# Attention probabilities: scores and transposes on TensorE's row halves, two heads at a time

**Trace summary.** The page is one execution under the profiler, slowest core; times in us unless marked ns, Lnnn a source line. Parts: engine busy times, 40 slices in busy tenths (PEclk is TensorE's granted clock), DMA queues, the critical chain, the costliest instruction groups (busy, mean ns, idle before and its releaser), DMA issues. The chain is left out here.

```text
span 2003.1 us, 24749 instructions
## 1 busy us (share of the span) xinstructions
PE 1677.2 (84%) x7972; PEld 827.1 (41%) x7973; DVE 1147.1 (57%) x2343; ACT 755.4 (38%) x1443; POOL 173.4 (9%) x204
## 2 busy tenths in 40 slices
PE   5365429997679997278979988999979999999999
PEld 3233314443346664123433433444434444444444
DVE  6889873433542221387777787878866333333332
ACT  3223341101443332167757767777743101111100
POOL 2234335000000001010010010000000000000000
PEclk8665659999889999589989999999989999999999
DMA  7355245001652223678988997988850000100001
GB/s 244 114 165 196 90 150 230 1 1 43 229 173 83 83 83 104 216 160 166 176 152 159 177 183 151 165 160 162 159 163 22 22 22 22 43 1 0 1 27 58
DMA packets 371714, 227.97 MB, mean 114 GB/s; under 512 B 301984, under 2 KB 320672, under 8 KB 370080
## 3 DMA queue, kind: packets, MB, share of 16 engines
q1 hardware_dynamic: 361184, 197.35, 40.7%
q0 software_dynamic: 6720, 22.03, 3.4%
q10 hardware_dynamic: 3712, 7.34, 1.1%
HBM read 89.01 MB, written 42.21 MB: 66 GB/s over the span
## 5 line engine op out<-in xcount | busy, mean ns | idle before, releaser
L1197 ACT ACTIVATE f_silu<-f_psG 128x512 f32<-128x512 f32 x88 | 52.5, 597 | 552.9 <-PE f_psU L155 552.9
L1246 DVE SCALAR_TENSOR_TENSOR f_silu<-f_psU,f_silu 128x512 f32<-128x512 f32 x88 | 60.9, 692 | 310.5 <-ACT f_silu L1197 310.5
L1625 ACT ACTIVATE pn<-p,rinv 128x512 f16<-128x512 f32 x256 | 183.0, 715 | 88.9 <-DVE rinv L1690 88.9
L1700 DVE TENSOR_REDUCE nmx<-psS 128x1 f32<-128x512 f32 x256 | 174.8, 683 | 65.3 <-PE psS L1582 64.9
L1631 ACT ACTIVATE p<-psS,nmx 128x512 f32<-128x512 f32 x256 | 174.7, 682 | 77.2 <-DVE nmx L1700 77.0
L1695 DVE SCALAR_TENSOR_TENSOR pn<-p,rinv,pn 128x512 f16<-128x512 f32 x256 | 190.7, 745 | 15.4 <-ACT pn L1625 15.4
L1550 PE MATMUL psC<-pT,kvs 128*128 128x512 f16 x256 | 98.9, 386 | 50.7 <-DVE cx L1735 50.7
L155 PE MATMUL f_psD<-f_w,f_hT 128*128 128x512 f16 x352 | 133.5, 379 | 0.0
L154 PE MATMUL f_psD<-f_w,f_hT 128*128 128x512 f16 x352 | 133.5, 379 | 0.0
L153 PE MATMUL f_psD<-f_w,f_hT 128*128 128x512 f16 x352 | 133.5, 379 | 0.0
L1231 DVE SCALAR_TENSOR_TENSOR x<-f_psD,x 128x512 f32<-128x512 f32 x96 | 65.2, 689 | 97.3 <-PE f_psD L155 97.3
(11 more groups left out here) (288 smaller groups left out, 3388.2 us busy)
## 6 DMA issues: line engine op xcount, KB each, us to landing
e_raw<-in_w_e SPq DMA_DIRECT2D x24, 768.0 KB, 4.7
KK<-k_pair SPq DMA_DIRECT2D x128, 128.0 KB, 2.5
f_raw<-in_w SPq DMA_DIRECT2D x12, 1024.0 KB, 5.1
expert_inputs<-zeros SPq DMA_DIRECT2D x8, 1280.0 KB, 7.9
e_x<-expert_inputs SPq DMA_DIRECT2D x39, 256.0 KB, 2.7
expert_outputs<-e_y SPq DMA_DIRECT2D x39, 256.0 KB, 2.0
Q<-q_pair SPq DMA_DIRECT2D x128, 64.0 KB, 2.0
f_raw<-in_w_s SPq DMA_DIRECT2D x6, 768.0 KB, 6.2
```

Of the source, the lines that this page charges most:

```text
L1625: nc.scalar.activation(pn[slot][:, 0, :], p32[t][:, :], ACT.Copy, scale=rinv[:, t:t + 1]).then_inc(s_phi, 1)
L1700: nc.vector.tensor_reduce(nmx[:, st:st + 1], psS[st % 2][:, :], AX.X, ALU.max, negate=True).then_inc(s_max, 1)
```

**Old kernel.**

| what | value |
|---|---|
| median of 3 runs | 2006.3 us (2004.19 to 2006.54) |
| profiled execution, its time | 2005.19 us |
| its span, first to last instruction | 2003.1 us |
| TensorE matmul busy | 1677.2 us (84%) |
| VectorE busy | 1147.1 us (57%) |
| ScalarE busy | 755.4 us (38%) |
| GpSimd busy | 173.4 us (9%) |
| mean granted TensorE clock | 0.907 of full speed |

**Reference program.**

```python
q_hk = (hidden_q @ Wq.T).reshape(b, s, H, K)
q_big = jnp.einsum('bshk,hkq->bshq', q_hk, w_kc_q)
...
kv_rope = kv_c * cos[None] + _rotate_half(kv_c) * sin[None]
q_r = jnp.einsum('bshq,hqr->bhsr', q_big, W_qr)          # r: 64 a head
k_r = jnp.einsum('bld,hdr->bhlr', kv_rope, W_kr)
scores = jnp.einsum('bhsr,bhlr->bhsl', q_r, k_r)
attn = jax.nn.softmax(scores, axis=-1)
ctx_c = jnp.einsum('bhsl,bld->bhsd', attn, kv_rope)
ctx_lat = jnp.einsum('bhsd,hkd->bshk', ctx_c, w_kc_kv)
out = ctx_lat.reshape(b, s, H * K) @ Wo.T
```

**Change tried.** The re-layout of queries and keys by DMA falls away. A score tile is now three matmuls over 64 rows for each of two heads, the first head on rows 0 to 63 of TensorE and the second on rows 64 to 127, written to two banks of one PSUM tile (psS, one buffer). One operation takes both heads' maxima. The exponentials stay one a head; GpSimd multiplies them by the inverse sums, in fp32. TensorE transposes the result in fp32, each 128x128 block as two pieces of 64 rows, into one PSUM tile (psT, one buffer); ScalarE copies the high half of both heads out of it in one operation of 1024 elements, and VectorE the low half in another. The output is summed in PSUM over four heads at a time, not 16, and added to x four times as often. The rows of the next batch are transposed by TensorE too. Shown are the lines taken out that matter, then those put in; queries(), keys() and context() keep their arithmetic.

```diff
-            def lay_keys(p):
-                sp.wait_ge(s_klo, p + 1)
-                upto(sp, s_S, NT * (2 * p - 2))
-                for e in range(2):
-                    for half in range(2):
-                        sp.dma_start(KK[(2 * p + e) % 4][half * R:(half + 1) * R, :, :],
-                                     kt[e * R:(e + 1) * R, :, :]).then_inc(s_KK, 16)
-            def lay_queries(p):
-                sp.wait_ge(s_qlo, p + 1)
-                upto(sp, s_S, NT * (2 * p - 2))
-                for e in range(2):
-                    for hl in range(2):
-                        sp.dma_start(Q[(2 * p + e) % 4][hl * R:(hl + 1) * R, :],
-                                     qt[e * R:(e + 1) * R, hl, :]).then_inc(s_QQ, 16)
...
-                    sp.dma_start_transpose(pT[G % 3][:, :, :, t * P:(t + 1) * P].rearrange("p h l s -> p (h l) s"),
-                                           pn[slot][:, :, :].rearrange("p h l -> p (h l)")).then_inc(s_T[G % 2], 16)
...
-                        q = Q[G % 4][:, st * P:(st + 1) * P]
-                        nc.tensor.matmul(psS[st % 2][:, :], q, KK[G % 4][:, 0, :], start=True, stop=False)
-                        nc.tensor.matmul(psS[st % 2][:, :], q, KK[G % 4][:, 1, :], start=False, stop=True).then_inc(s_S, 1)
...
-                nc.scalar.activation(pn[slot][:, 0, :], p32[t][:, :], ACT.Copy, scale=rinv[:, t:t + 1]).then_inc(s_phi, 1)
...
-            def low(G, t):
-                slot = G % 2 * NT + t
-                v.wait_ge(s_phi, NT * G + t + 1)
-                nc.vector.scalar_tensor_tensor(pn[slot][:, 1, :], p32[t][:, :], rinv[:, t:t + 1], pn[slot][:, 0, :],
-                                               ALU.mult, ALU.subtract).then_inc(s_pn, 1)
...
-            def take(G, t):
-                b = G // H
-                v.wait_ge(s_out, NT * G + t + 1)
-                xs = keep.x[:, 4 * b + t, :]
-                nc.vector.scalar_tensor_tensor(xs, psO[t][:, :], 1.0 / SC, xs, ALU.mult, ALU.add).then_inc(s_acc, 1)
...
+        Q = [sc.sb(f"Q{i}", [P, 2, S], FP16) for i in range(2)]
+        K = [sc.sb(f"K{i}", [P, 2, S], FP16) for i in range(2)]
+        p32 = [[sc.sb(f"p32_{i}_{h}", [P, S]) for h in range(2)] for i in range(2)]
+        pT = [sc.sb(f"pT{i}", [P, 2, 2, NT, S], FP16) for i in range(2)]
+        cx = [sc.sb(f"cx{c}", [P, 2, S], FP16) for c in range(CX)]
+        nmx, rsum, rinv = (sc.sb(n, [P, 2, 2]) for n in ("nmx", "rsum", "rinv"))
+        psO = [sc.ps(f"psO{i}") for i in range(2)]
+        psT = sc.ps("psT", (P, 2, 512))
+        psS = sc.ps("psS", (P, 2, 512))
...
+        def turned_to(n, hl):
+            t = n % NT
+            return pT[n // NT % 2][:, hl, :, :, t * P:(t + 1) * P].rearrange("p h l (q s) -> p q (h l) s", q=2)
+        turned_from = psT[:, :, :].rearrange("p q (m s) -> p q m s", m=2 * NT)
+        def unit(p, t):
+            i = 2 * (p - 3) + t // 3
+            if not 0 <= i < NT * NH // 4 or t == 0:
+                return None
+            return (i, *((0, 3), (3, 4), (0, 4))[t - 1])
+        STEPS = range(NP + 4)
+        ADD = [[(0, 0), (0, 3), (1, 2), (2, 1)], [(0, 1), (1, 0), (1, 3), (2, 2)]]
+        STATS = [(0, 2), (1, 1), (2, 0), (2, 3)]
+        NORMED = [(3, 1), (4, 1), (5, 1), (6, 1)]
+        MOVED = [(3, 2), (4, 2), (5, 2), (6, 2)]
...
+            for p in range(NP):
+                for t in range(NT):
+                    n = NT * p + t
+                    pool.wait_ge(s_r, n + 1)
+                    for h in range(2):
+                        nc.gpsimd.tensor_scalar(p32[n % 2][h][:, :], p32[n % 2][h][:, :], rinv[:, n % 2, h:h + 1],
+                                                1.0, ALU.mult, ALU.mult).then_inc(s_norm, 1)
...
+            def scores(p, t):
+                for i, j in ((0, 0), (0, 1), (1, 0)):
+                    for h in range(2):
+                        rows = slice(h * R, (h + 1) * R)
+                        last = nc.tensor.matmul(psS[:, h, :], Q[p % 2][rows, i, t * P:(t + 1) * P],
+                                                K[p % 2][rows, j, :], start=(i, j) == (0, 0), stop=(i, j) == (1, 0))
+                        if (i, j) == (1, 0):
+                            last.then_inc(s_S, 1)
+            def turned(n):
+                for h in range(2):
+                    pe.wait_ge(s_norm, 2 * n + h + 1)
+                upto(pe, s_tlo, n)
+                for h in range(2):
+                    for l in range(NT):
+                        for part in range(2):
+                            rows = slice(part * R, (part + 1) * R)
+                            last = nc.tensor.transpose(
+                                psT[:, part, (h * NT + l) * R:(h * NT + l + 1) * R],
+                                p32[n % 2][h][rows, l * P:(l + 1) * P], keep.ident[rows, part * R:(part + 1) * R])
+                            if (h, l) == (1, NT - 1):
+                                last.then_inc(s_tp, 1)
+            def context(p, h):
+                b = p // HP
+                pe.wait_ge(s_tlo, NT * (p + 1))
+                upto(pe, s_clo, 2 * p + h)
+                split_matmuls(nc, psC[:, :], [(lambda hl, l=l: keep.kvs[:, B + b, hl, l * P:(l + 1) * P],
+                                               lambda hl, l=l: pT[p % 2][:, hl, h, l, :])
+                                              for l in range(NT)]).then_inc(s_ctx, 1)
+            def project(i, first, end):
+                g, t = i // NT, i % NT
+                if first == 0:
+                    pe.wait_ge(s_clo, 4 * g + 4)
+                    upto(pe, s_acc, i - 1)
+                for k in range(first, end):
+                    head = 4 * g + k
+                    cs = lambda hl: cx[head % CX][:, hl, t * P:(t + 1) * P]
+                    ws = lambda hl: keep.wvo[:, head % H, hl, :]
+                    nc.tensor.matmul(psO[t % 2][:, :], cs(0), ws(0), start=k == 0, stop=False)
+                    nc.tensor.matmul(psO[t % 2][:, :], cs(0), ws(1), start=False, stop=False)
+                    last = nc.tensor.matmul(psO[t % 2][:, :], cs(1), ws(0), start=False, stop=k == 3)
+                if end == 4:
+                    last.then_inc(s_out, 1)
+            for p in STEPS:
+                for t in range(NT):
+                    n = NT * p + t
+                    if real(n):
+                        if t == 0:
+                            pe.wait_ge(s_klo, p + 1)
+                            pe.wait_ge(s_qlo, p + 1)
+                        upto(pe, s_exp, 2 * n)
+                        scores(p, t)
+                    if t == 0 and 0 <= p - 2 < NP:
+                        context(p - 2, 1)
+                    if t == 1 and p + 1 < NP:
+                        queries(p + 1, 4, 12)
+                    if t == 2 and 0 <= p - 1 < NP:
+                        context(p - 1, 0)
+                    if t == 3 and p + 2 < NP:
+                        pe.wait_ge(s_qlo, p + 2)
+                        if at := coming(p, t - 1, MOVED):
+                            pe.wait_ge(s_xlo, NT * at[0] + at[1] + 1)
+                        keys(p + 2)
+                    if u := unit(p, t):
+                        if p == 3 and t == 1:
+                            pe.wait_ge(s_wvo, 16)
+                        project(*u)
+                    if at := coming(p, t, MOVED):
+                        pe.wait_ge(s_xn, NT * at[0] + at[1] + 1)
+                        pe.wait_ge(s_qlo, p + 2)
+                        for c in range(KD):
+                            last = nc.tensor.transpose(psQK[:, c * P:(c + 1) * P], xn[:, c * P:(c + 1) * P],
+                                                       keep.ident[:, :])
+                        last.then_inc(s_xt, 1)
+                    if real(n - 1):
+                        turned(n - 1)
+                    if t == 0 and p + 1 < NP:
+                        if p == 0:
+                            pe.wait_ge(s_wqc, 16)
+                        if (p + 1) % HP == 0:
+                            pe.wait_ge(s_xlo, NT * ((p + 1) // HP))
+                        if p == HP - 2:
+                            pe.wait_ge(s_kvs, 32 * (B - 1))
+                        pe.wait_ge(s_klo, p + 2)
+                        queries(p + 1, 0, 4)
...
+            def high(n):
+                a.wait_ge(s_tp, 2 * n + 2)
+                if n % NT == 0:
+                    upto(a, s_ctx, 2 * (n // NT - 2) + 2)
+                nc.scalar.activation(turned_to(n, 0), turned_from, ACT.Copy).then_inc(s_thi, 1)
+            def exponentials(n, h):
+                i = n % 2
+                a.wait_ge(s_max, n + 1)
+                upto(a, s_r, n - 1)
+                upto(a, s_tp, 2 * (n - 2) + 2)
+                nc.scalar.activation(p32[i][h][:, :], psS[:, h, :], ACT.Exp, bias=nmx[:, i, h:h + 1],
+                                     accum_out=rsum[:, i, h:h + 1]).then_inc(s_exp, 1)
+            def context(p, h):
+                c = 2 * p + h
+                a.wait_ge(s_ctx, c + 1)
```

(197 more changed lines are left out.)

115 lines of the change are left out of this document (7 added, 108 removed).

**Predicted.** TensorE's work, 20.5 us a pair of heads, was taken as the bound; with waits on VectorE's loop near 19 us, 20.9 us. That is 0.65 us more for each of 32 pairs, about 21 us: 2027 us, range 1965 to 2090.

**After the run.** The kernel now needs 1.0% more time.

The changed kernel takes 2025.85 us (median of 4 runs, 2024.94 to 2027.75) against 2006.21 us. The ratio is 1.0101, 95% interval 1.0084 to 1.0119: slower by about 20 us. The profiled execution has a span of 2023.7 us against 2003.1.

The account below looks back on a forecast made before the run.

Parts of the forecast that it names:

- TensorE's sum: Attention, TensorE's work per pair of heads after the change: 20.5 us against 17.6 before, 24.3 if only the scores overlap.
- The transposes and the slot: TensorE, per pair: 64 fp32 half transposes cost 3.8 us if two halves overlap, 7.6 if not; a matmul slot 0.223 us.
- Scores side by side: TensorE, per pair: scores go from 16 slots to 24 half-height ones, costing 12, or 2.7 us, if halves run side by side.
- The pace before: Attention in the old kernel: 79 maxima in 200 us make 2.53 us a score tile, 20.25 us a pair of heads.
- Waits between two tight loops: Attention: loops near 19 us (VectorE's) and 20.5 us (TensorE) feed each other and leave waits, so a pair takes 20.9 us.
- the loop of maxima, exponentials and inverses: One score buffer: 3.35 us a step, nothing overlapped; with VectorE's other operations 17.5 us a pair, about 19 with combine work.
- The strongest contrary case: TensorE: a pair of half transposes costs half as much; sum 18.6 us, pair 19.3, kernel 1975 us; faster given 0.35.

**Why the prediction was right, and where its terms were off.**

The attention is 32 pairs of heads, eight to each of four batches. A slot is 0.215 us, the distance from one full-height matmul (128 rows) of 512 columns to the next. A quiet pair is one in the last batch, where no rows of a next batch are prepared.

**Main cause, shown: TensorE got more work than it lost, and past the first four pairs it sets the pace after the change.** In the last batch it is busy 39.00 of 39.00 us, and a quiet pair takes 19.39 us against 17.92. With 2.57 us of TensorE work added to each pair (both heads' scores on the same rows) the pair grew by 2.57 us and the kernel to 2104.4 us. With 56 of a pair's 64 half transposes left out the quiet pair fell to 17.65 us and the kernel to 1987.8. With VectorE's low halves cut from 1.214 to 0.281 us the quiet pair stayed at 19.39 us (2022.4 us in all, against 2025.9). Before, a pair was 79 slots of TensorE work, 17.0 us, and in most of the rest TensorE waited. So its work rose by about 2.4 us a pair, 76 us in 32 pairs, and its listed waits in the stage fell from 70.6 to 23.1 us, 47.5 less. By this estimate 28 us are left; the stage from the first maximum to the next stage's start got 26 us longer.

**The forecast of about 21 us more (2027 us) came out: 2025.9 us.** It named TensorE's sum as the bound, and that held. That it lies within 2 us of the time is luck: it had 20.9 us a pair after and 20.25 before, where the means were 19.74 and 19.23, and it left out the start and the end. Two errors cancelled, a sum too large and a pace before too slow: had only the sum been right, 19.39 us against 20.25 would have read as faster.

**The transposes and the slot, mis-sized.** The forecast put the 64 half transposes at 3.8 us a pair if halves overlap, from 0.119 us a whole one. The run with most of them left out gives 0.031 us each, 2.0 us. It also put a slot at 0.223 us instead of 0.215, 0.6 us too much on 75 slots. But there is a cost that the sum did not have. 63 full-height slots (13.6 us), 12 slots of scores (2.6) and 2.0 make 18.2 of the 19.39 us. The other 1.2 us goes at the changes between full-height and half-height work, ten a pair, about 0.12 us each (an estimate, worked out from what is left). With whole blocks transposed, where only the scores are half-height and eight changes are left, 63 and 12 slots and 32 transposes of 0.109 us leave 1.0 of 20.60 us, again 0.12 each. At such a change the weight load sits idle for 0.42 us, where it idles 0.12 between full-height slots. That the load is the reason was not tried. Scores and transposes come to 5.8 us a pair where 16 score slots took 3.4.

**Scores side by side, right.** 24 half-height matmuls cost 12 slots: the run that puts them on the same rows adds exactly the other 12. The Trainium skill, TensorE: Matmul & The Clock Gate, "Part 3: Packing small matmuls — row/col tiling", says that matmuls on different rows of the array run concurrently. The trace agrees: six took 0.74 us to the next matmul, and 1.39 us on the same rows.

**The pace before, misread.** The forecast took 20.25 us a pair from one 200 us stretch, which holds the slowest pairs of the stage (24.46 and 24.27 us). The mean over 31 pairs was 19.23 us, and a quiet pair 17.92. After the change the mean is 19.74. So the pair lost 0.51 us and not 0.65, although the quiet pair lost 1.47.

**Waits between two tight loops, wrong.** On top of TensorE's sum the forecast put 0.4 us a pair, for waits between TensorE and the loop of maxima, exponentials and inverses. TensorE shows no wait in the last batch; the pairs of 20.1 us in the earlier ones carry four transposes of the next batch's rows on TensorE itself (0.109 us each) and a wait of about 0.26 us for VectorE, which takes part in making those rows.

**The strongest contrary case, half right.** It was that a half transpose costs half as much, so that a pair takes 19.3 us and the kernel 1975 us. The half transposes are that cheap (2.0 us a pair against its 1.9), and a quiet pair did come to 19.39 us, though by 1.2 us at the shape changes and not by the waits that it had added. The gain did not come because the pair before took 19.23 us on average, and 17.92 when quiet, and not 20.25.

**Where the freed DMA went.** 31 pairs at the raised pace of a quiet pair would be 45.6 us more; the pairs took 15.9 us more. The other 30 us is unevenness that the change took away. A run of the old kernel without its repeated gathers of expert rows took 11.8 us less, so about 12 of the 30 were waits for these gathers, with the slower clock that went with them (in the slowest two pairs the granted clock was 0.87 and 0.93 of full speed, and 1.00 without the gathers). The gathers shared the DMA engines, about 90% busy, with the transposes; after the change no wait for gathered rows is listed. TensorE's largest wait before, 50.7 us for VectorE's low half of the contexts, is 1.9 us after the change; in the old kernel without the gathers it was still 40.9 us. What else made it so long was not taken apart.

**Start and end, not in the forecast.** The first maxima come 6.5 us earlier; the DMAs that laid keys out, for which TensorE waited 5.2 us in the old profile, are gone. The end is 10.2 us longer: after the last scores 84 projection matmuls are left instead of 48, 36 slots or 7.8 us, because four heads are projected together. Both were read from the traces, and neither was tried alone.

**What to carry to other kernels.**

When work moves from a nearly full queue to a nearly full engine, add up the engine's slots in the quietest pair or tile, not over a stretch with disturbances in it: the quiet pair tells what the change costs (1.47 us here), the disturbances what it can give back (30 us in 31 pairs). Two row halves gave half-height matmuls twice the rate here (0.74 us for six scores against 1.39), but count the changes of shape too: put half-height work together (transposes straight before scores cost 1.38 us, apart 1.61). Count also what is left to do after the last input; the larger group at the end of this pipeline left 36 slots more, once.

**What the runs showed of the hardware.**

- Half-height fp32 transposes of 64 by 128 took 0.031 us each in a row of 16 on alternating halves. Whole ones came 0.109 us apart, so the two halves of a block cost little more than half of a whole block. How much of that is due to halves running side by side, and how much to the 64 columns that each half moves, was not tried.
- At a change between full-height and half-height work the weight load, which otherwise runs ahead, sat idle for 0.42 us, and about 0.12 us of TensorE's time was lost each time (an estimate from 19.39 us a pair, which the run with whole blocks bears out).
- VectorE's time for 1024 elements in one operation was 1.222 us (maxima), against 0.682 for 512: about 0.14 us saved a pair of operations. It was worth little here, since VectorE does not set the pace in a quiet pair.
- GpSimd scaled a 128x512 fp32 tile in 0.740 us, faster than the 1.156 us that its subtraction to fp16 of the same size took in the kernel before, and between 1000 and 1200 us no other engine's listed wait ends on it.
